# PSUM banks of a two-layer attention kernel: weighing in two banks instead of one, the rest in six instead of seven

## What was changed

The weighing of the second half of the queries goes to bank 7, that of the first half to bank 6. The first weighing step of a half waits for the transposition of the half before the last one, the last user of its own bank. Bank 6 is taken out of what the plan gives to score items, maximum tiles and small results in the attention stage. Order of work, widths, SBUF buffers and the gate stage's banks stay.

```diff
-PV_BANK = 7
+PV_BANKS = (6, 7)
 LATE_BANK = 6
...
         if small_at(b, g, n):
-            take(small_at(b, g, n), BANK // 2, PV_BANK)
-        take(("E", no), width(*STEPS[n // 2])[1], PV_BANK)
+            take(small_at(b, g, n), BANK // 2, PV_BANKS[0])
+        take(("E", no), width(*STEPS[n // 2])[1], PV_BANKS[0])
         if no + AHEAD < B * GROUPS * SLOTS:
-            take(("M", no + AHEAD), piece_of((no + AHEAD) % SLOTS)[3], PV_BANK)
+            take(("M", no + AHEAD), piece_of((no + AHEAD) % SLOTS)[3], PV_BANKS[0])
...
-    ps, ps_pv = kept.ps, kept.ps[:, PV_BANK]
+    ps, ps_pv = kept.ps, [kept.ps[:, n] for n in PV_BANKS]
...
-            nc.vector.transpose(turned[:].rearrange("p k c -> p (k c)"), ps_pv).then_inc(pv_turned, 1)
+            nc.vector.transpose(turned[:].rearrange("p k c -> p (k c)"), ps_pv[t]).then_inc(pv_turned, 1)
...
             if first:
-                after(pe, pv_turned, group_no(b, g) * 2 + t)
+                after(pe, pv_turned, group_no(b, g) * 2 + t - 1)
                 if t == 0 and g == 0:
                     pe.wait_ge(v_loaded[b % 2], TILES * 16 * (b // 2 + 1))
                     if b == 0:
-                        gate.banks_free(pe, PV_BANK)
-                        nc.tensor.matmul(ps_pv, q_stack[0][0:PRODUCTS, 0, 0:P], k_stack[0][0:PRODUCTS, 0, 0:BANK],
-                                         start=True, stop=True)
+                        for n, bank in enumerate(ps_pv):
+                            gate.banks_free(pe, PV_BANKS[n])
+                            nc.tensor.matmul(bank, q_stack[0][0:PRODUCTS, 0, 0:P], k_stack[0][0:PRODUCTS, 0, 0:BANK],
+                                             start=True, stop=True)
             for h in range(HG):
-                ins = nc.tensor.matmul(ps_pv[h * VW:h * VW + VC, q0 - t * BANK:q0 - t * BANK + w],
+                ins = nc.tensor.matmul(ps_pv[t][h * VW:h * VW + VC, q0 - t * BANK:q0 - t * BANK + w],
                                        v[b % 2][:, j, g * HG + h], probs[:, (s * HG + h) % RP, 0:w],
                                        start=first, stop=last)
```

## The program it belongs to

```python
for layer in (0, 1):
    xn = layernorm(x)
    q, k, v = split_heads(xn @ wq), split_heads(xn @ wk), split_heads(xn @ wv)   # layer 0: ternary weights
    scores = einsum('bhqd,bhkd->bhqk', q, k) / 4
    scores = where(causal, scores, lowest)
    out = einsum('bhqk,bhkd->bhqd', softmax(scores), v)
    s = merge_heads(out) @ wo (+ b)
    # layer 0: sigmoid(xn @ w1) * (xn @ w2) @ w3;  layer 1: the two largest of four of silu(xn @ wg) * (xn @ wu), @ wd
    x = x + s * silu(mlp(xn))
```

## The kernel as it stood

| | before |
|---|---|
| time, median of 3 (lowest to highest) | 1554.82 us (1553.77 to 1563.8) |
| profiled execution, its own time | 1558.64 us |
| its span | 1556.9 us |
| PE busy | 1460.5 us (94%) |
| DVE busy | 1257.2 us (81%) |
| ACT busy | 936.0 us (60%) |
| POOL busy | 480.7 us (31%) |
| granted TensorE clock, mean | 0.979 |

### One profiled run, no edit

One profiled execution on the slowest core, in us unless ns is written; L12 is line 12 of the kernel. 1 busy time (PEld: TensorE's weight loads), 2 busy tenths in 40 slices (PEclk: granted clock), 3 DMA queues, 4 the chain that ended last, 5 costly groups with the idle time before them and its releaser, 6 DMA issues.

```text
span 1556.9 us, 52126 instructions
## 1 busy us (share of the span) xinstructions
PE 1460.5 (94%) x22428; PEld 942.3 (61%) x22428; DVE 1257.2 (81%) x1927; ACT 936.0 (60%) x1358; POOL 480.7 (31%) x647
## 2 busy tenths in 40 slices
PE   5989998999999998978999999997999999999996
PEld 4868785445455454446888888885545545545543
DVE  7766757998998887847888888888898898898871
ACT  5545565776776776774444454431677676676684
POOL 2544442335334344352000000000233434434434
PEclk9999999999999999999999999996999999999998
DMA  3467821524615416014122122149441442532301
GB/s 136 140 148 171 216 81 60 129 58 109 131 46 132 108 49 183 17 49 138 35 83 81 50 82 83 44 87 160 88 112 46 137 104 58 143 84 65 106 4 56
DMA packets 119974, 148.22 MB, mean 95 GB/s; under 512 B 10720, under 2 KB 92768, under 8 KB 119392
## 3 DMA queue, kind: packets, MB, share of 16 engines
q1 hardware_dynamic: 119744, 144.88, 36.2%
HBM read 93.19 MB, written 50.86 MB: 93 GB/s over the span
## 4 chain that ended last, share of the span: by engine, by line
PE 77%; DVE 14%; issue 3%; ACT 2%; POOL 2%; DMA 1%; SPq 1%; POOLq 0%; DVEq 0%; ACTq 0%
PE ps L1533 15%; PE ps L1576 15%; PE ps L1598 14%; PE ps L832 11%; PE ps L868 8%; DVE max_in L1422 6%; PE ps L843 4%; PE ps L1508 3%; PE ps L854 2%; PE ps L1538 2%; ACT a_probs L1394 1%; PE ps L1498 1%; DVE f_hT L491 1%; DVE f_hid L675 1%; DVE f_beats L711 1%
## 5 line engine op out<-in xcount | busy, mean ns | idle before, releaser
L1422 DVE TENSOR_REDUCE max_in<-ps 128x2 f32<-128x1024 f32 (+3 forms) x768 | 700.7, 948 | 107.1 <-PE ps L1533 76.6
L1394 ACT ACTIVATE a_probs<-ps 128x1024 f32<-128x1024 f32 (+3 forms) x768 | 596.9, 809 | 252.4 <-PE ps L1576 249.6
L1533 PE MATMUL ps<-a_stack 96*32 96x512 bf16 (+5 forms) x5736 | 412.1, 329 | 32.5 <-DVE max_in L1422 20.5
L1576 PE MATMUL ps<-a_stack 99*32 99x512 bf16 (+3 forms) x6144 | 388.1, 328 | 7.9 <-DVE f_g_out L734 3.9
L1598 PE MATMUL ps<-a_probs,a_v 128*17 128x512 f32 (+3 forms) x3072 | 319.3, 487 | 6.1 <-POOL a_probs L1326 3.1
L1533 PEld LDWEIGHTS ps<-a_stack 96*32 96x32 bf16 (+1 forms) x5736 | 164.4, 96 | 240.0 <-DVE max_in L1422 92.1
L832 PE MATMUL ps<-f_xT,f_up 128*128 128x512 f32 x1152 | 288.2, 401 | 15.2 <-DVE f_xT L654 7.3
L1326 POOL TENSOR_SCALAR_AFFINE_SELECT a_probs<-a_probs 128x512 f32<-128x512 f32 x256 | 164.5, 643 | 366.5 <-ACT a_probs L1394 366.4
L832 PEld LDWEIGHTS ps<-f_xT,f_up 128*128 128x128 f32 x1152 | 215.3, 191 | 70.2 <-DVE f_hid L675 13.7
L1576 PEld LDWEIGHTS ps<-a_stack 99*32 99x32 bf16 x6144 | 123.6, 96 | 122.3 <-issue 34.7
L1538 PE MATMUL ps<-causal,ident_b 128*32 128x32 bf16 (+2 forms) x3820 | 187.3, 186 | 0.0
(11 more groups left out here) (111 smaller groups left out, 1320.2 us busy)
## 6 DMA issues: line engine op xcount, KB each, us to landing
a_stack<-qk_parts SPq DMA_DIRECT2D x384, 128.0 KB
qk_parts<-f_parts SPq DMA_DIRECT2D x32, 768.0 KB, 6.0
values<-f_v_out SPq DMA_DIRECT2D x16, 544.0 KB, 4.3
a_v<-values SPq DMA_DIRECT2D x64, 136.0 KB, 2.5
gate<-f_g_out SPq DMA_DIRECT2D x16, 512.0 KB, 3.0
a_g_in<-gate SPq DMA_DIRECT2D x32, 256.0 KB, 3.8
f_x_in<-in_x SPq DMA_DIRECT2D x8, 512.0 KB, 4.6
a_x_old<-in_x SPq DMA_DIRECT2D x16, 256.0 KB, 2.8
```

Of the source, the lines that this page charges most:

```text
L1394: nc.scalar.activation(probs[:, at:at + 2, 0:w], pair_at(("E", no), w), ACT.Exp).then_inc(exp_done, 1)
L1422: nc.vector.tensor_reduce(max_in[:, gn % 2, piece, 2 * p:2 * p + 2, i], pair_at(("M", no), w), AX.X, ALU.max).then_inc(max_taken, 1)
L1533: ins = nc.tensor.matmul(out[c:c + strip], q_stack[g][0:PRODUCTS, head, i * P + c:i * P + c + strip], keys, start=True, stop=True)
L1576: ins = nc.tensor.matmul(out[c:c + VW], k_stack[g][0:PRODUCTS + MAXROWS, head, j * P + c:j * P + c + VW], q_stack[g][0:PRODUCTS + MAXROWS, ...
```

## A guess before measuring

TensorE, 98% busy in attention, was taken to set the pace. Before 1554.8 us, minus 1 for the removed wait, plus 26 for new bank stalls, gave 1580 us, between 1556 and 1615.

## On the chip

The edit cost 10.2% of the run time.

| | before | after |
|---|---|---|
| time, median of 4 (lowest to highest) | 1557.79 us (1553.77 to 1563.8) | 1716.93 us (1715.42 to 1718.87) |
| span of the profiled execution | 1556.9 us | 1715.6 us |
| PE busy | 1460.5 us (94%) | 1490.1 us (87%) |
| TensorE's idle time (span less busy) | 96.4 us | 225.5 us |
| DVE busy | 1257.2 us (81%) | 1271.6 us (74%) |

The ratio is 1.1019 (95% interval 1.0976 to 1.1062): 159 us slower, 10%, where 26 us were forecast.

The account below looks back on a forecast made before the run.

Parts of the forecast that it names:

- the removed wait: Attention stages: a half's first weighing product waiting for the transposing read of the half before; gain about 0 to 3 us.
- the direction and the mechanism: Attention banks: slower; time until a bank is needed again falls from 1.8 to 1.5 us, so score items may wait 0.6 us.
- a VectorE that starts late: Maximum tiles: VectorE needs 2.09 us for two and often starts late, behind a transposition of 0.71 us.
- The failed term of the sum: Attention, 384 pairs of slots: new 0.6 us stall in one pair of eight (29 us) to one of twenty (12 us); some 26 us.
- slack before: Attention, 300 to 400 us: TensorE, busy 98%, sets the pace; VectorE is busy 89%, ScalarE 71%.
- VectorE catches up in each stall: Attention: VectorE catches up during each new stall, so the cost is some 26 us, between 12 and 29 us.
- The strongest counter-argument: Attention banks: three pairs serve wide items before and after alike, no stall appears, jitter shrinks; 1551 us, no separate chance given.

## Looking back

### Why the prediction was wrong

**The main cause.** A bank taken from the rotation of score items (read by ScalarE's exponential) and maximum tiles (read by VectorE's reduction) makes TensorE wait for the readers of its banks: 155.0 us in 285 waits after the change, 23.9 us in 41 waits before, in a kernel that is 159 us slower (1557.79 to 1716.93 us). With six banks for the plan and the single weighing bank left as it was, the kernel took 1718.42 us with the same number of waits, so the bank is all of it.

**Right: the removed wait was worth nothing.** The forecast said that no weighing product waits for the transposition of the half before, so the second weighing bank gains 0 to 3 us. Both lists of waits lack that entry, and the two kernels of six banks, with one weighing bank and with two, took 1718.42 and 1716.93 us, with intervals of their ratios that overlap.

**Right: the direction and the mechanism.** It said that the time between an item's last product and the next need for its bank shrinks below what a reader takes, and that a score item then waits some 0.6 us for a wide maximum tile. The trace after shows such a wait, 0.52 us at 485.71 us, and the mean of the 285 is 0.54 us. The forecast also named a VectorE that starts late as a reason; for this wait it had been idle for 1.14 us and began as soon as the tile was full. With the reductions cut to half the columns, and nothing else changed, the changed kernel took 1607.36 us: 110 us less.

**Wrong: how often.** The failed term of the sum is the count. The forecast put a new stall in about one pair of slots in eight, less what is absorbed: 26 us, or 43 stalls of 0.6 us in 384 pairs of slots. There were 244 more. It had reasoned from means: 3.6 items in flight instead of 4.2, hence 1.5 us in place of 1.8. What stalls is the short end of the distribution, and that can be counted from the program: over both layers, items whose bank was last written three items back or fewer are 425 of some 1460 with seven banks and 845 with six, 153 of them two back. Three back leaves the reader two further items, which is one slot: 1.16 us on the mean before (259 exponentials from 300 to 600 us), and the reduction of a wide tile alone takes 1.22 us.

The distance alone does not make the wait. Held item for item against the trace, only 8 of the 425 waited for a reader, and 235 of the 845. Every second slot has a weighing step (1.03 us where it is widest), and where one lies between, the reader mostly has time: with six banks 56 of 585 such items waited. The items that mostly wait have none between and a bank last held by a wide item (two banks). The counts, over both layers:

| plan | 3 back or fewer | of them waited | of them no weighing step between, after a wide item | of these waited | time, us |
|---|---|---|---|---|---|
| seven, wide items in aligned pairs | 472 | 9 | 8 | 0 | 1555 |
| seven banks (before) | 425 | 8 | 14 | 0 | 1557 |
| six, wide items in aligned pairs | 944 | 169 | 104 | 89 | 1678 |
| six banks (after) | 845 | 235 | 170 | 142 | 1717 |
| five banks | 1117 | 325 | 304 | 216 | 1831 |

With six banks the 142 make 86.9 of the 128.8 us that score items and maximum tiles of the loop waited for readers. This table is a count and no experiment: no run moved the weighing steps alone.

The forecast also looked at one reader only. With six banks 34.4 us of the waits were for a bank that the exponential still read, against 3.4 us with seven.

**Wrong: that there was slack before.** The forecast took 98% busy for a TensorE at its own pace that seldom waits. With halved reductions and seven banks the kernel took 1500.69 us, 56 us less, with 2348 products between 300 and 400 us instead of 2240. So the kernel before already waited for VectorE's reads, and 40 us of that had stood in PE's busy time (1460.5 against 1420.6 us for the same products). Its weight loads showed it, in the list of waits of the kernel before (total us, times, longest):

```profile
PEld ps L1533 <- DVE max_in L1422: 92.1, 206, 4.1
...
PEld ps L1576 <- DVE max_in L1422: 31.5, 96, 0.5
```

302 times a weight load waited for the reduction, where the products (PE) have 32 such waits: the products before them still ran in the record and covered the rest. Read so, they are near misses that one bank less turns into full waits; that reading fits the two kernels with halved reductions, but was not tested by itself. The Trainium skill, page "Perfetto Trace Analysis", section "Identifying the Most-Contended Engine", says that matmul busy share is a poor measure of how close TensorE is to its limit, and names the busy share of weight loads as one of two better ones. The traces agree: between 300 and 400 us the weight loads' share is 43.14% in the kernel of 1717 us, 50.46% in that of 1558 and 59.53% in that of 1501, while the products' share says 85.74, 98.28 and 100.00. It is no count of work, though: from the second kernel to the third it rose by 18%, the products by 5%.

**Not borne out: that VectorE catches up in each stall.** The forecast subtracted something for that. VectorE does idle more after the change (its reduction waits 153.1 us for L1533, against 76.6), but 131 us of added waits went with 159 us of added time. Nothing shows as given back.

**The strongest counter-argument also fell.** It said that wide items rotate through three pairs of banks with six or seven, so that the seventh hardly matters. With wide items held to the pairs (0,1), (2,3), (4,5), seven banks took 1554.84 us and six 1677.54: a bank that only narrow items use is worth 123 us.

**What part the plan's choices have.** Aligned pairs give 39 of the 159 us back with six banks and nothing to speak of with seven (ratio to before 0.9981). The other 120 us stay with six banks and this rule; whether a plan that weighs the readers' times, or keeps short distances to places with a weighing step between, could win more of them was not tried. With reductions of half the columns six banks still took 107 us more than seven; there TensorE waited 35.4 us for banks that the exponential read and 30.0 us for banks that the reduction read, and the rest is open.

A bank was handed on only whole in all of these kernels. The Trainium skill, page "PSUM — Partial Sum Buffer", section "PSUM bank collisions raise a hardware error", states that two engines must not touch one bank in the same 32 partitions at once even at different columns, so the two halves of a bank's columns can't be handed on separately. No run here shows that.

### What to carry to other kernels

Before giving a bank to a buffer, look for the wait that it would remove; here there was none, and the bank came out of a rotation that two readers of up to 1.23 us kept nearly full. For a rotation of buffers planned at build time, count for every item how far back its buffer was last used and what work lies between, with the old number and the new. The short distances with a long read before and no long work between show where it will wait (14 and 170 of them here, with 0 and 142 waits); the mean number in flight does not. Check the waits of the weight loads as well as those of the products before you call TensorE free of waits. Where an item needs several buffers, look up in the plan which reader held it: the list of waits named the wrong one for 15.5 us in one of these kernels.

### What was not expected of the hardware

- A TensorE that the record shows 98% busy at a granted clock of 1.00 (300 to 400 us) gave back 56 us of 1557 when the reductions were halved, and its busy time fell by 40 us with the same products. Only the weight loads' waits (92.1 and 31.5 us for the reduction) and their busy share hinted at it.
- Each bank counts, and not only the first one taken: seven, six and five banks took 1556.75, 1718.42 and 1831.37 us, 162 and 113 us a step.
- The same short distance that hardly ever made TensorE wait with seven banks (8 of 425 items) did so for 235 of 845 with six.
- The reduction takes 948 ns on the mean in the kernel with seven banks and 950 ns with six, where nothing else differs, and the kernel 162 us more: the reads did not get slower, their banks are wanted again sooner.
